# Two-layer cross-attention: the output's low part ahead of the gram product's result on VectorE, and two gram products in a row on TensorE

## The diff under test

In the second layer, VectorE takes the output's low part (`split_o_lo`) ahead of the first of the slot's two products with a gram result (`context_product`). In slot 9 of a half whose output projection is the second layer's, TensorE does the slot's two gram products one behind the other, ahead of the last two pieces of the projection; until now the second one stood behind these.

```diff
@@ VectorE, each slot
                     if su and su[3] == 0:
                         key_sums(*su)
                         key_sums_inverse(*su)
+                    if pu and pu[3] == 1:
+                        split_o_lo(*pu)
                     if u := of(*a, lag=4, count=2 * G, layers=(1,)):
                         context_product(*u, 0)
-                    if pu and pu[3] == 1:
-                        split_o_lo(*pu)
                     if su and su[3] == 1:
                         key_sums_inverse(*su)
@@ TensorE, slots 5 to 9
                         project(out_bank(c), wo_hl, o_of, c, range(3))
                         if gu:
                             gram_product(*gu, 0)
+                        gram_pair = gu and prev == 1 and c == KC - 1
+                        if gram_pair:
+                            gram_product(*gu, 1)
                         project(out_bank(c), wo_hl, o_of, c, range(3, KC - 1))
                         if not split:
                             project(out_bank(c), wo_hl, o_of, c, range(KC - 1, KC)).then_inc(op_ready, 1)
                         elif c == 1:
                             pe.wait_ge(o_lo, G * n)
                             for d in range(2):
                                 project(out_bank(d), wo_hl, o_of, d, range(KC - 1, KC)).then_inc(op_ready, 1)
-                        if gu:
+                        if gu and not gram_pair:
                             gram_product(*gu, 1)
```

## The computation

```python
q, k_t, v_t = heads(x @ W_q), heads(text @ W_k), heads(text @ W_v)
probs_t  = softmax(q @ k_t.T * scale)
text_out = probs_t @ v_t
qsem  = l2norm(probs_t @ text)             # its length comes from the gram matrix text @ text.T
fused = q @ k_ip.T * scale + 0.5 * (qsem @ l2norm(ip).T)
ip_out = (softmax(fused) * mask) @ v_ip
out = (text_out + ip_out) @ W_out + b_out + x
```

## The kernel as it stood

| | before |
|---|---|
| time, median of 3 runs | 1270.11 us (1269.15 to 1270.89) |
| the profiled execution's own time | 1270.19 us |
| its span in the profile | 1268.4 us |
| PE (TensorE matmul) busy | 1234.4 us, 97% |
| DVE (VectorE) busy | 744.2 us, 59% |
| ACT (ScalarE) busy | 630.8 us, 50% |
| POOL (GpSimd) busy | 445.9 us, 35% |
| granted TensorE clock, mean | 0.997 of full speed |

### Its profile

One profiled execution on the slowest core, in us unless ns is written; L12 is line 12 of the kernel. 1 busy time (PEld: TensorE's weight loads), 2 busy tenths in 40 slices (PEclk: granted clock), 3 DMA queues, 4 the chain that ended last, 5 costly groups with the idle time before them and its releaser, 6 DMA issues.

```text
span 1268.4 us, 23618 instructions
## 1 busy us (share of the span) xinstructions
PE 1234.4 (97%) x7742; PEld 1029.5 (81%) x7742; DVE 744.2 (59%) x1363; ACT 630.8 (50%) x2013; POOL 445.9 (35%) x391
## 2 busy tenths in 40 slices
PE   8999998999999999999999999999999999999987
PEld 8999976787778777877788888888888888888865
DVE  4324367666666666665556666666666666666654
ACT  4223425444444444444656656555555555656541
POOL 1200015333232423233344453444435444354341
PEclk9999999999999999999999999999999999999999
DMA  6788622232231313135334231312312122131121
GB/s 234 242 301 294 253 58 52 71 92 81 64 97 55 102 49 108 52 106 154 101 85 132 56 92 42 88 29 57 91 42 89 27 67 81 43 89 28 55 78 43
DMA packets 105354, 123.08 MB, mean 97 GB/s; under 512 B 43579, under 2 KB 69163, under 8 KB 104975
## 3 DMA queue, kind: packets, MB, share of 16 engines
q1 hardware_dynamic: 101551, 104.80, 27.5%
q0 software_dynamic: 3680, 16.78, 3.8%
HBM read 82.95 MB, written 37.26 MB: 95 GB/s over the span
## 4 chain that ended last, share of the span: by engine, by line
PE 88%; DVE 4%; ACT 3%; issue 2%; DMA 1%; POOL 1%; SPq 1%; DVEq 0%; ACTq 0%; POOLq 0%
PE a_proj_ps L1279 39%; PE a_t_ps L1221 10%; PE a_s_ps L1198 10%; PE a_o_ps L1256 6%; PE ups L498 6%; PE ups L495 6%; PE a_t_ps L1237 5%; PE a_g_ps L1237 4%; ACT a_e L1012 2%; PE mps L572 1%; PE a_s_ps L1279 1%; DVE a_o_hl L1038 1%; DVE a_prod L1084 1%; DMA x1T<-a_outs 0%; DVE a_e L1054 0%
## 5 line engine op out<-in xcount | busy, mean ns | idle before, releaser
L822 POOL TENSOR_TENSOR a_e<-a_e,a_den 128x616 f32<-128x616 f32 (+1 forms) x160 | 191.3, 1195 | 586.2 <-DVE a_den L1072 586.1
L1279 PE MATMUL a_proj_ps<-x_hl,wq_hl 128*128 128x512 f32 x1200 | 304.8, 398 | 1.4 <-PEq L139 1.4
L1279 PE MATMUL a_proj_ps<-a_o_hl,wo_hl 128*128 128x512 f32 x1155 | 295.6, 400 | 5.6 <-DVE a_o_hl L1038 5.6
L1279 PEld LDWEIGHTS a_proj_ps<-x_hl,wq_hl 128*128 128x128 f32 x1200 | 216.8, 188 | 59.3 <-issue 15.1
L1279 PEld LDWEIGHTS a_proj_ps<-a_o_hl,wo_hl 128*128 128x128 f32 x1155 | 209.2, 189 | 61.9 <-issue 14.3
L985 ACT ACTIVATE a_pT<-a_t_ps 96x1024 f32<-96x1024 f32 x160 | 163.4, 1022 | 156.9 <-PE a_t_ps L1221 90.1
L1012 ACT ACTIVATE a_e<-a_s_ps,a_row_max 128x73 f32<-128x73 f32 x640 | 194.2, 337 | 0.0
L1198 PE MATMUL a_s_ps<-a_key_bd,a_q_hl 128*128 128x308 f32 x960 | 174.6, 317 | 5.7 <-issue 2.6
L1221 PEld LDWEIGHTS a_t_ps<-a_ident,a_e 128*96 128x96 f32 x1280 | 141.7, 126 | 41.0 <-issue 30.2
L1221 PE MATMUL a_t_ps<-a_ident,a_e 128*96 128x128 f32 x1280 | 167.4, 274 | 2.1 <-ACT a_pT L985 2.1
L1198 PEld LDWEIGHTS a_s_ps<-a_key_bd,a_q_hl 128*128 128x128 f32 x960 | 139.1, 189 | 13.7 <-issue 7.7
(11 more groups left out here) (103 smaller groups left out, 1333.2 us busy)
## 6 DMA issues: line engine op xcount, KB each, us to landing
a_res<-xT SPq DMA_DIRECT2D x40, 256.0 KB, 3.0
x1T<-a_outs SPq DMA_DIRECT2D x40, 256.0 KB, 3.1
a_xraw<-x1T SPq DMA_DIRECT2D x40, 256.0 KB, 2.8
a_xraw<-xT SPq DMA_DIRECT2D x35, 256.0 KB, 2.8
a_res<-x1T SPq DMA_DIRECT2D x35, 256.0 KB, 3.6
outT<-a_outs SPq DMA_DIRECT2D x35, 256.0 KB, 3.1
keys<-kst SPq DMA_DIRECT2D x20, 308.0 KB, 3.4
a_key_bd<-keys SPq DMA_DIRECT2D x320, 19.2 KB, 2.2
```

The costliest lines, as they stand in the source:

```text
L822: nc.gpsimd.tensor_tensor(v, v, r.unsqueeze(3).to_broadcast([P, 2, HG, keys_of(layer)]), ALU.mult).then_inc(prob_done, 1)
L1279: mm = nc.tensor.matmul(bank, w[:, a, k, c * P:(c + 1) * P], rhs[:, b, k, :], start=(k == 0 and a == b == 0), stop=(k == k_of - 1 and a == 1))
```

## On the chip

Faster: a run takes 0.52% less time than it did.

| | before | after |
|---|---|---|
| time, median | 1270.11 us (1269.15 to 1272.46, 5 runs) | 1263.73 us (1262.81 to 1264.66, 5 runs) |
| ratio, 95% interval | | 0.9948 (0.9937 to 0.9960) |
| the profiled execution's own time | 1270.19 us | 1263.70 us |
| its span | 1268.4 us | 1261.9 us |

The kernel is faster by 6.4 us, half a per cent. 1266.0 us was forecast, with a range down to 1264.6, so the gain is larger than the range allowed.

What follows compares the result with a forecast made beforehand. The prediction took TensorE to bound the stretch from 700 to 1220 us; removing seven waits for the output's low part gave 1270.1 - 4.1 = 1266.0 us, with a range of 1264.6 to 1268.4.

Steps and rivals of the forecast that it cites:

- The mechanism: Slot 6, second layer: VectorE subtracts in idle time before the gram product, removing TensorE's 0.61 us wait without delaying the product.
- 7 x 0.59 = 4.1 us: Slot 6's waits for the output's low part, in seven halves: listed idle time falls away, a gain of 4.1 us.
- The wait for the exponentials: TensorE's next scores after slot 6: some gain may return as waits for ScalarE's exponentials, 0.2 us at most before; counted nothing.
- The gram products in a row: 0.81 us of gram work moves ahead of six projection matmuls; last output 0.81 us later, near 909.9; counted as nothing.
- The way to slower that was named: 0.61 us returns as exponential waits and later residual pushes TensorE 7 x 0.81 = 5.7 us, giving 1275.8 us; slower 0.03.
- the two terms put at nothing: Possible waits for exponentials at the next scores, and the gram work moved ahead of the projection's last pieces; each counted 0.

## Looking back

### Why the prediction was wrong in size

The main cause of the measured gain is that TensorE no longer stands still in slot 6 (one of the ten steps of a half, which is the work on one sequence in one layer) for the low part of the output's last group of heads: 0.89 us in each of six halves and 0.74 us in the seventh, 6.1 us beside a measured 6.4. The step of the prediction that failed is the size of this stall, which it put at 4.1 us.

- **The mechanism was right.** It was said that the subtraction would run in VectorE's idle time before the gram result, that the seven stalls would go, and that the product wouldn't be delayed. All three came: the listed stalls fell from seven to none, and the product starts 1.22 us behind the gram product's start (1.23 before). With the early subtraction in slot 6 alone the kernel took 1265.1 us, beside 1271.1 us of the kernel before.
- **The step that failed is the size of the stall.** "7 x 0.59 = 4.1 us" took the listed idle time. The interval from one slot's scores to the next fell from 9.75 to 8.86 us. The listed idle time begins at the end of a matmul's listed 0.40 us, while in an unbroken row the next one starts 0.24 us after it. With VectorE's order as before and the second gram product put into the wait, slots 6 and 7 together shrank by 0.88 us as well, so the stall did cost that much. With 6.1 in place of 4.1 us the sum gives 1264.0 us, below the range by this term alone.
- **The wait for the exponentials went the other way.** Before the change TensorE's scores of slot 6 waited 0.2 us for ScalarE's exponentials of slot 5, in each of six halves. It was feared that part of the gain would return as longer waits for them, since ScalarE's chain in slot 6 doesn't start earlier. In slot 6 that chain did stay where it was, but the next scores had room. And the subtraction moved in slot 4 too, where it had delayed VectorE's row maxima of slot 5, and with them the exponentials, by 0.2 us; the 1.2 us of listed waits went to nothing, and slot 5 became 0.19 us shorter, 1.1 us in all. The prediction looked at the move in slot 6 only. With the move in slot 6 alone these waits stayed at 1.2 us.
- **The gram products in a row were counted as nothing and cost about a microsecond.** The reasons given were that VectorE would begin its residual (the last step of an output) no later than before, and that the exponentials for the next scores were over by then. The residual began 0.30 us later, measured against the next scores. Within a loop iteration that cost nothing: slots 9 and 0 change by 0.09 us up and 0.08 us down. At the two places where the loop over pairs of halves jumps back, VectorE takes 2.4 to 2.5 us from its last residual to its next product, and that product comes 0.47 and 0.83 us later behind TensorE's scores; TensorE then waits 0.17 and 0.45 us for the query's low part. In part that is the later residual, in part TensorE's own shorter crossing of one edge and VectorE's slightly longer crossing of both. The gram pair alone left the time at 1272.6 us beside 1271.1 us of before (ratio 1.0009, interval 0.9999 to 1.0019) with the two edges 1.1 us longer; VectorE's part alone took 1262.3 us. What the pair is worth beside the early subtraction on one chip wasn't run; the edges say 0.8 us of loss (47.98 us with both parts against 47.21 us with VectorE's part alone).
- **The way to slower that was named** had the residual push 0.81 us into TensorE in each of seven halves. TensorE was pushed at the two loop edges only, 0.7 us together, and no stall was handed back as waits for the exponentials.

So the sum by slots is 6.1 + 1.1 - 0.7 = 6.5 us, where 4.1 + 0 + 0 was forecast. That the two terms put at nothing come to only 0.4 us together is luck.

### What to carry to other kernels

Price a stall of TensorE by the spacing of starts (from the last matmul before it to the first behind it, less the spacing in an unbroken row), not by the listed idle time: of the 0.89 us that this stall cost, the spacing shows 0.83 and the listed idle time 0.61. When an instruction is moved in every slot, follow it in the slots where nothing seems to wait for it: there it can still stand ahead of the work that another engine's next wait hangs on. A change at the end of a loop body is judged at the loop's edge, where each engine has its own delay before its first instruction.

### What the runs showed of the hardware

Crossing the edge of this loop costs engines differently: in the kernels before and after the change TensorE shows 0.9 to 1.4 us of issue time at it (time in which it waited for nothing that the profile shows), and VectorE 2.4 to 2.5 us. The Trainium skill's page "Runtime: NRT & Kernel Launch", section "Instruction fetch mechanics", says that a taken branch to a target outside the fetched window stalls an engine for the fetch; the delays at the edges alone fit that, but no run here separates the fetch from the rest of the edge.
